# Where the feed-forward weights are made: ahead of the first batch, or behind the first and second embedding

## The chip, the core and the metric

The kernel runs as one program on one core of one Trainium2 chip. The metric is the device time of one execution in microseconds (us); the median of three executions is compared. TensorE is called PE here, VectorE DVE, ScalarE ACT, GpSimd POOL, and SP is the engine that issues most DMAs.

## The reference, cut to what matters

64 images and 64 texts are embedded, mixed by a selective scan, and sent through a feed-forward part. The sequence is 196 image patches and 128 text tokens, 192 channels wide.

```python
h = conv16x16(x) + conv_b + pos_emb                      # (64, 196, 192)
h = concat([h, emb[rosa(x_txt)]], axis=1)                # (64, 324, 192)
h = h + mamba(layernorm(h))     # w_in, silu, w_x, w_dt, softplus, scan, gate, w_out, norm, gamma, beta
h = h + ffn(layernorm(h))

# the feed-forward part; its weights are scaled by coefficients first
for i, e in enumerate([96, 144, 192]):
    for j, r in enumerate([2, 3, 4]):
        a = alpha_e[i] * alpha_r[j]
        C0 += a * outer(h_idx < r * e, d_idx < e);  c0b += a * (h_idx < r * e)
        C1 += a * outer(d_idx < e, h_idx < r * e);  c1b += a * (d_idx < e)
W0, b0, W1, b1 = w_fc * C0, b_fc * c0b, w_proj * C1, b_proj * c1b
out = new_gelu(h @ W0.T + b0) @ W1.T + b1
```

`rosa` finds for each text position the longest suffix that occurred before and predicts the token that followed it; the embedding row of that token is used.

## The kernel before

**Preparation.** Ahead of the first batch the kernel loads all weights (SP, lines 357 to 365, and POOL, lines 485 to 490). DVE computes the suffix match of all 64 texts at once (lines 919 to 927, two rounds of four instructions on 128x4096 elements). It then goes on through a chain in which each instruction waits for the one before (`link` adds one to the semaphore `dve_prep` and waits for it). The chain is, in this order:

- the coefficients `coef` (L934), the three rows `G` of the coefficient masks (L935, L938), and the scaling of `w0`, the first feed-forward weight (L943 to L948);
- the table of text rows, `rows_f` (L951 to L958), behind the DMA of line 368, which brings the upper half of `best` to the lower partitions;
- PE meanwhile turns `G` from a row into columns with 36 matmuls of one column (L761), and then transposes `rows_f` (L765);
- DVE copies the columns (L962) and scales `b0`, `w1` and `b1` (L964 to L973), makes the diagonal matrices `d_diag` (L976), adds the bias to `pos` (L978), copies `row_table` (L981), and turns `A` into decay rates (L984).

At the end of the chain `dve_prep` is at `ALL_DVE`. PE, ACT, POOL and SP each wait for `ALL_DVE` before they start the steps.

**Steps.** Each engine runs the same list of steps: `EMBED`, `PRE`, `FIRST`, `SECOND`, a loop over 30 pairs of steps, and four steps that drain the pipeline. A step handles several batches at once, in 16 units j: the batch two ahead is embedded (front: image convolution L865, item P0; text gather on POOL, L559 and L564; norm; projection "M", L807), the next one has its scan prepared (ahead: X0 L842, D, Z, `dt` and `u`, both sent through DRAM and read back replicated), the current one is scanned (drive L539 on POOL, decay L636 on ACT, scan L1004 and weigh L1014 on DVE, sums L788 and L789 on PE), and the one behind goes through the feed-forward part. `EMBED` has only a front. `PRE` has a front and an ahead. `FIRST` is the first step with a scan, and `SECOND` the first with a feed-forward part, so that `w0`, `b0`, `w1` and `b1` are first read in `SECOND`. Within a step the order on each engine is written out by hand, by the `if j == ...` lines. In `EMBED` and `PRE` DVE does only the embedding:

```python
def embed():                                   # unit j == 7
    wait(dve, h_posted, s.batch.count(1, 1))
    bank = wait_filled(dve, s, "P0")
    nc.vector.tensor_tensor(h[:, f.par, 0:2, :], bank[...], pos[:], ALU.add)    # L1031
    wait_drained(dve, s, "P0")
    moments(f, 0, h[:, f.par], (txt_copied, f.count(1, 1)))                     # L994, L997
```

`big` holds `dt_rep`, `u_rep`, `dBx` and `prod`; the last 4 of its 16 pieces are `prod`, first written by DVE in `FIRST`. `y_ps` is the PSUM tensor of the sums, first written by PE in `FIRST` at j == 1. `gT` is the buffer of the feed-forward part's hidden layer; the preparation uses it as scratch.

Of the kernel before, what the change touches and what calls it, by code (L numbers as in the profile page):

```python
# [7 lines left out]
ALU = mybir.AluOpType  # L8
ACT = mybir.ActivationFunctionType
AX = mybir.AxisListType  # L10

P = 128
# [3 lines left out]
EMBED_CHOICES = (96, 144, 192)  # L16
RATIO_CHOICES = (2, 3, 4)
# [3 lines left out]
SLOWEST = -1e-25  # L21
# [18 lines left out]
CHUNKS = 4  # L40
# [4 lines left out]
DRIVES = 4  # L45
PRODS = 4
# [54 lines left out]
def build(nc, img_d, txt_d, convw_d, convb_d, pos_d, posid_d, emb_d, win_d, wx_d, wdt_d, bdt_d, alog_d, dskip_d,  # L101
# [3 lines left out]
    NTOK, C = out_d.shape[1:]  # L105
    DI, NS = alog_d.shape
    R = wdt_d.shape[0]
    H = wfcT_d.shape[1]
# [3 lines left out]
    KD = DI // P  # L112
    KH = H // P
    CH = C // 2
# [11 lines left out]
    with ExitStack() as ctx:  # L126
# [7 lines left out]
        y_ps = ctx.enter_context(nc.psum_tensor("y_ps", [P, 2, BANK], F32))  # L134
        work = [ctx.enter_context(nc.psum_tensor(f"work{i}", [P, BANK], F32)) for i in range(WORK)]
# [18 lines left out]
        b1 = sb("b1", [P, C])  # L154
# [184 lines left out]
        g_cols = small[:, 20:20 + 3 * KH].rearrange("p (i m) -> p i m", i=3)  # L339
        c1 = small[:, 40:43]  # L340
        far = small[:, 44:44 + NE_BLOCKS]
        G = bcr[:, :, :, :, :].rearrange("p a b q t -> p (a b q t)")[:, 0:3 * H].rearrange("p (i h) -> p i h", i=3)
        convb = res[:, 0, :]

        block = ctx.enter_context(nc.Block())
# [126 lines left out]
        def _(pool):  # L472
# [69 lines left out]

            def step(s):
                f, a, b, c = s.batch.plus(2), s.batch.plus(1), s.batch, s.batch.plus(-1)
                for j in range(UNITS):
                    n = j + DRIVES - 1
                    if n < UNITS:
# [67 lines left out]
        def _(act):  # L615
# [30 lines left out]
            def step(s):  # L646
                f, a, c = s.batch.plus(2), s.batch.plus(1), s.batch.plus(-1)

                def gates(of, item, first, names):
                    for m in names:  # L650
                        bank = wait_filled(act, s, f"{item}{m}")
                        nc.scalar.activation(xz[:, of.par, first + m, :], bank[:, 0:NTOK], ACT.Copy)\  # L652
                            .then_inc(drains(s, f"{item}{m}"), 1)

                def hidden(names):
                    for m in names:
                        bank = wait_filled(act, s, f"F{m}")
                        nc.scalar.activation(gT[:, m, :], bank[:, 0:NTOK], ACT.Identity, bias=b0[:, m:m + 1])\  # L658
                            .then_inc(drains(s, f"F{m}"), 1)
# [94 lines left out]
        @block.tensor  # L754
        def _(pe):

            pe.wait_ge(dve_prep, G_READY)
            pe.wait_ge(pool_prep, POOL_CONST)
            for i in range(3):
                for m in range(KH):  # L760
                    last = nc.tensor.matmul(work[0][:, i * KH + m:i * KH + m + 1], G[0:1, i, m * P:(m + 1) * P],  # L761
                                            ones[0:1, :], start=True, stop=True)
            last.then_inc(pe_prep, 1)
            pe.wait_ge(dve_prep, ROWS_READY)
            nc.tensor.transpose(work[1][:, 0:64], rows_f[0:64, :], ident[0:64, 0:64]).then_inc(pe_prep, 1)  # L765
            pe.wait_ge(act_prep, ACT_CONST)
# [27 lines left out]
            def step(s):  # L794
# [38 lines left out]
                for j in range(UNITS):  # L833
                    if j == 0 and s.behind:
                        sums(c, UNITS - 1)
                    if j > 0 and s.scan:
                        sums(s.batch, j - 1)
                    if j == 0 and s.ahead:
# [57 lines left out]
                    if j == 14 and s.behind:  # L896
                        bank, full = begin(s, "G1")
                        to_tokens((2,), bank, gT, w1, KH).then_inc(full, 1)

            run(pe, step)  # L900

        @block.vector
        def _(dve):
            prep = [0]

            def link(ins):
                ins.then_inc(dve_prep, 1)
                prep[0] += 1
                dve.wait_ge(dve_prep, prep[0])
# [19 lines left out]
            dve.wait_ge(weights_in, WEIGHTS)  # L929
            dve.wait_ge(vectors_in, VECTORS)  # L930
            dve.wait_ge(pool_prep, POOL_CONST)

            for i in range(3):
                link(nc.vector.tensor_scalar(coef[:, i, :], alpha_r, alpha_e[:, i:i + 1], None, ALU.mult))  # L934
            link(nc.vector.memset(G, 0.0))  # L935
            for i, e in enumerate(EMBED_CHOICES):
                for j, r in enumerate(RATIO_CHOICES):
                    link(nc.vector.tensor_scalar(G[:, i, 0:r * e], G[:, i, 0:r * e], coef[:, i, j:j + 1], None,  # L938
                                                 ALU.add))
            assert prep[0] == G_READY  # L940

            scr = gT[:, :, :].rearrange("p m t -> p (m t)")[:, 0:H]
            link(nc.vector.scalar_tensor_tensor(scr[0:CH, :], G[0:CH, 1, :], half_mask[0:CH, :], G[0:CH, 2, :],  # L943
                                                ALU.mult, ALU.add))
            link(nc.vector.tensor_tensor(w0[:, 1, :], w0[:, 1, :], scr[0:CH, :], ALU.mult))
            link(nc.vector.tensor_tensor(scr[0:CH, :], G[0:CH, 0, :], G[0:CH, 1, :], ALU.add))
            link(nc.vector.tensor_tensor(scr[0:CH, :], scr[0:CH, :], G[0:CH, 2, :], ALU.add))
            link(nc.vector.tensor_tensor(w0[:, 0, :], w0[:, 0, :], scr[0:CH, :], ALU.mult))  # L948
            dve.wait_ge(top_in, 16)
            low = slice(0, 64)  # L950
            link(nc.vector.tensor_tensor(best[low, 0, :], best[low, 0, :], best[low, 1, :], ALU.max))  # L951

            link(nc.vector.tensor_copy(best_i[low, :], best[low, 0, :]))
            link(nc.vector.tensor_scalar(best_i[low, :], best_i[low, :], NTXT - 1, None, ALU.bitwise_and))
            link(nc.vector.tensor_tensor(rows_f[low, :], best_i[low, :], row_base[low, :], ALU.add))
# [3 lines left out]
            assert prep[0] == ROWS_READY  # L959

            dve.wait_ge(pe_prep, 1)
            link(nc.vector.tensor_copy(g_cols, work[0][:, 0:3 * KH].rearrange("p (i m) -> p i m", i=3)))  # L962
            for i in (1, 0):
                link(nc.vector.tensor_tensor(g_cols[:, i, :], g_cols[:, i, :], g_cols[:, i + 1, :], ALU.add))  # L964
            link(nc.vector.tensor_tensor(b0[:], b0[:], g_cols[:, 0, :], ALU.mult))
            link(nc.vector.tensor_reduce(c1, coef, AX.X, ALU.add))
            for i in (1, 0):
                link(nc.vector.tensor_tensor(c1[:, i:i + 1], c1[:, i:i + 1], c1[:, i + 1:i + 2], ALU.add))
            lo = 0
            for i, e in enumerate(EMBED_CHOICES):  # L970
                link(nc.vector.tensor_tensor(w1[:, :, lo:e], w1[:, :, lo:e],
                                             g_cols[:, i, :, None].broadcast_to([P, KH, e - lo]), ALU.mult))
                link(nc.vector.tensor_scalar(b1[:, lo:e], b1[:, lo:e], c1[:, i:i + 1], None, ALU.mult))  # L973
                lo = e
            for k in range(KD):
                link(nc.vector.tensor_scalar(d_diag[:, k, :], ident[:], d_skip[:, k:k + 1], None, ALU.mult))  # L976
            dve.wait_ge(pos_in, 48)
            link(nc.vector.tensor_tensor(pos[:], pos[:], convb[:, None, :].broadcast_to([P, 2, C]), ALU.add))  # L978

            dve.wait_ge(pe_prep, 2)  # L980
            link(nc.vector.tensor_copy(row_table[:], work[1][:, 0:64]))  # L981

            dve.wait_ge(act_prep, 1)
            link(nc.vector.tensor_scalar(A[:], A[:], -1.0, SLOWEST, ALU.mult, ALU.min))  # L984
            assert prep[0] == ALL_DVE

            for q in range(2):
                nc.vector.memset(obuf[0:1, q, 2, 0:1], 0.0).then_inc(out_stored[q], 1)
# [36 lines left out]
            def step(s):  # L1025
# [39 lines left out]
                for j in range(UNITS):  # L1065
# [16 lines left out]
                    if s.scan:  # L1082
                        weigh(s.batch, j)

            run(dve, step)


# [3 lines left out]
PLACES = 3  # L1091
ACT_CONST = 3
TOPS = 1 + 2 * 4 + 2
G_READY = TOPS + 3 + 1 + 9
ROWS_READY = G_READY + 5 + 6
ALL_DVE = ROWS_READY + 17 + 2


# [39 lines left out]
```

## Time and profile before

| | us |
|---|---|
| median of 3 executions | 4306.86 |
| lowest and highest of the 3 | 4303.36, 4318.04 |
| the profiled execution, its own time | 4311.07 |
| span of its profile | 4309.3 |
| busy: PE, DVE, ACT, POOL | 3703.7, 3839.4, 3336.9, 3742.7 |
| mean granted clock of PE | 0.899 |

The span runs from the first to the last instruction of the profiled execution. Times in the views count from the start of the span. The clock is a share of the full 2.4 GHz; it has two levels, 1.00 and 0.50 (1.2 GHz), and values between are means over a stretch.

### The profile page before, as it was taken

The page shows a single profiled execution, that of the slowest core. Times are in us where ns is not written, and L with a number is a line of the kernel's source. Part 1 is how long each engine was busy: PE and PEld are TensorE (multiplying, and loading weights), DVE is VectorE, ACT ScalarE, POOL GpSimd, SP SyncE. Part 2 cuts the span into 40 slices and gives each one's busy share as a digit, 9 for nine tenths or more (in the row PEclk, how much of TensorE's full clock was granted, in tenths as well). Part 3 has the DMA queues.
Part 4 walks back from the last instruction along what each step waited for, and adds up shares of the span by engine and source line. Part 5 has one row for each costly group of instructions (what it writes and reads, how often), then busy time and mean ns, then how long its engine had stood idle before and what let it go on. Part 6 is the DMA issues. An engine that isn't in the chain of part 4 may idle for free.

```text
span 4309.3 us, 67837 instructions
## 1 busy us (share of the span) xinstructions
PE 3703.7 (86%) x18213; PEld 2259.4 (52%) x18213; DVE 3839.4 (89%) x3768; ACT 3336.9 (77%) x6023; POOL 3742.7 (87%) x2786
## 2 busy tenths in 40 slices
PE   2688988888888889889889888888899889888886
PEld 2345555555555555555555555555555555555554
DVE  6699999999999999989989999999989989989985
ACT  1588788788787887887887788887888887887874
POOL 3698898898898899889898899899899888899884
PEclk9699899999999998988988999989988988989987
DMA  2323323323323333333323333332332332333330
GB/s 56 132 94 119 126 95 113 128 96 110 128 98 108 128 102 104 128 102 104 128 99 107 128 100 106 128 103 103 128 110 96 128 108 98 128 102 104 122 104 11
DMA packets 187985, 464.60 MB, mean 108 GB/s; under 512 B 23701, under 2 KB 97236, under 8 KB 187952
## 3 DMA queue, kind: packets, MB, share of 16 engines
q1 hardware_dynamic: 182352, 463.54, 31.9%
q0 software_dynamic: 5600, 0.67, 0.1%
q8 instruction: 14, 0.23, 0.0%
q14 instruction: 19, 0.16, 0.0%
HBM read 388.14 MB, written 82.18 MB: 109 GB/s over the span
## 4 chain that ended last, share of the span: by engine, by line
PE 26%; DVE 22%; issue 19%; POOL 15%; ACT 12%; DMA 5%; DVEq 1%; POOLq 0%; ACTq 0%; SPq 0%
DVE states L1004 14%; PE work L807 13%; POOL big L539 8%; PE y_ps L789 6%; ACT states L636 5%; DMA big<-u_blocks 3%; PE work L865 2%; DVE big L1014 2%; DMA u_blocks<-u 2%; DVE stats L994 2%; POOL corr L590 1%; ACT L740 1%; POOL rstd L524 1%; PE y_ps L788 1%; PE y_ps L829 1%
## 5 line engine op out<-in xcount | busy, mean ns | idle before, releaser
L539 POOL TENSOR_TENSOR big<-big,bcr 128x972 f32<-128x972 f32 x1024 | 2296.1, 2259 | 269.9 <-DMA big<-u_blocks 203.7
L1004 DVE TENSOR_TENSOR_SCAN states<-states,big 128x972 f32<-128x972 f32 x1024 | 2235.2, 2183 | 270.0 <-ACT states L636 146.7
L636 ACT ACTIVATE states<-big,A 128x324 f32<-128x324 f32 x3072 | 1464.0, 524 | 228.3 <-DVE big L1014 217.1
L1014 DVE TENSOR_TENSOR big<-states,bcr 128x972 f32<-128x972 f32 x1024 | 1192.7, 1165 | 80.4
L789 PE MATMUL y_ps<-big,fold 128*32 128x324 f32 x6144 | 915.2, 472 | 213.4 <-DVE big L1014 212.3
L807 PE MATMUL work<-xT,w_in 96*128 96x324 f32 x1536 | 641.3, 567 | 155.3 <-ACT xz L652 153.4
L807 PEld LDWEIGHTS work<-xT,w_in 96*128 96x128 f32 x1536 | 342.1, 237 | 439.7 <-issue 192.7
L789 PEld LDWEIGHTS y_ps<-big,fold 128*32 128x32 f32 x6144 | 182.4, 110 | 669.8 <-DVE big L1014 357.6
L807 PE MATMUL work<-x2T,w 96*128 96x324 f32 x1536 | 471.9, 451 | 13.2 <-ACT gT L658 12.1
L807 PEld LDWEIGHTS work<-x2T,w 96*128 96x128 f32 x1536 | 277.6, 190 | 211.3 <-issue 83.3
L829 PEld LDWEIGHTS y_ps<-w,gT 128*128 128x128 f32 x1536 | 354.7, 252 | 25.9 <-issue 12.3
L829 PE MATMUL y_ps<-w,gT 128*128 128x192 f32 x1536 | 357.8, 406 | 6.8 <-ACT gT L739 6.8
L800 PEld LDWEIGHTS work<-ident 128*128 128x128 f32 x2048 | 251.8, 197 | 145.6 <-ACT xz L652 73.6
L800 PE MATMUL work<-ident 128*128 128x128 f32 x2048 | 288.6, 291 | 39.3 <-ACT xz L652 38.8
L652 ACT ACTIVATE xz<-work 128x324 f32<-128x324 f32 x384 | 161.4, 438 | 169.9 <-PE work L807 167.9
L865 PEld LDWEIGHTS work<-convw,img 128*128 128x128 f32 x1536 | 262.4, 199 | 53.8 <-issue 53.8
L865 PE MATMUL work<-convw,img 128*128 128x192 f32 x1536 | 281.0, 342 | 6.0 <-issue 6.0
L658 ACT ACTIVATE gT<-work,b 128x324 f32<-128x324 f32 x384 | 198.5, 525 | 107.2 <-PE work L807 103.7
L676 ACT ACTIVATE th<-work,b_dt 128x324 f32<-128x324 f32 x192 | 101.9, 530 | 190.5 <-PE work L814 185.9
L643 ACT ACTIVATE xn<-res,shift,rstd 128x192 f32<-128x192 f32 x384 | 181.2, 536 | 31.4 <-POOL shift L528 30.5
L788 PE MATMUL y_ps<-xz,d_diag 128*128 128x324 f32 x384 | 174.9, 541 | 8.2 <-DVE big L1014 8.2
L821 PE MATMUL work<-ident,xn 98*96 98x98 f32 (+1 forms) x768 | 111.6, 270 | 80.8 <-ACT xn L643 60.3
(131 smaller groups left out, 4625.1 us busy)
## 6 DMA issues: line engine op xcount, KB each, us to landing
big<-dt_blocks SPq DMA_DIRECT2D x256, 486.0 KB, 8.3
big<-u_blocks SPq DMA_DIRECT2D x256, 486.0 KB, 7.0
bcr<-bc_rows SPq DMA_DIRECT2D x128, 648.0 KB, 5.0
img<-img_dram SPq DMA_DIRECT2D x64, 588.0 KB, 3.7
u_blocks<-u SPq DMA_DIRECT2D x192, 162.0 KB
dt_blocks<-dt SPq DMA_DIRECT2D x192, 161.5 KB
out_dram<-obuf SPq DMA_DIRECT2D x64, 147.0 KB
out_dram<-obuf SPq DMA_DIRECT2D x64, 96.0 KB
```

Of the source, the lines that this page charges most:

```text
L539: nc.gpsimd.tensor_tensor(rows3(dBx[:, r, :]), rows3(u_rep[:, chunk, :]), bcr[:, b.par, 0, q, None, :].broadcast_to([P, ROWS, NTOK]), ALU. ...
L636: last = nc.scalar.activation(states[:, buf, t], dt_rep[:, chunk, t], ACT.Exp, scale=A[:, e, q:q + 1])
L643: nc.scalar.activation(out[:, t, :], x[:, t, :], ACT.Identity, bias=shift[:, which, t:t + 1], scale=rstd[:, which, t:t + 1]).then_inc(done, 1)
L658: nc.scalar.activation(gT[:, m, :], bank[:, 0:NTOK], ACT.Identity, bias=b0[:, m:m + 1])\
L788: nc.tensor.matmul(y, d_diag[:, k, :], xz[:, b.par, k, :], start=True, stop=False)
L789: last = nc.tensor.matmul(y[BLOCK * i:BLOCK * i + BLOCK, :], fold[:], prod[:, j % PRODS, r * NTOK:(r + 1) * NTOK], start=False, stop=(q == ...
L800: nc.tensor.matmul(bank[:, 0:P], ident[:], ident[:], start=True, stop=True)
L807: last = nc.tensor.matmul(bank[:, 0:NTOK], weights[:, k, n0:n0 + P], x[:, k, :], start=(k == 0), stop=(k == 1))
L829: last = nc.tensor.matmul(bank[:, i * C:(i + 1) * C], x[:, k, t0:t0 + P], weights[:, k, :], start=(k == 0), stop=(k == n - 1))
L865: last = nc.tensor.matmul(bank[:, t * C:(t + 1) * C], img[:, f.par, t0:t0 + P], convw[:, k, :], start=(k == 0), stop=(k == KT - 1))
L1004: nc.vector.tensor_tensor_scan(states[:, buf, 0:UNIT], states[:, buf, 0:UNIT], dBx[:, j % DRIVES, :], 0.0, ALU.mult, ALU.add).then_inc(sca ...
L1014: nc.vector.tensor_tensor(rows3(prod[:, r, :]), rows3(states[:, buf, 0:UNIT]), bcr[:, b.par, 1, q, None, :].broadcast_to([P, ROWS, NTOK]), ...
```

## The change

The order of the preparation is changed. `d_diag`, `pos` and `A` come first, then the row table, and `ALL_DVE` is reached behind the copy of `row_table`. Everything that makes the feed-forward weights becomes two functions. DVE calls `hidden_weights` at the end of the step `EMBED` and `last_weights` at the end of the step `PRE`. PE runs the 36 matmuls on `G` at the end of its own `PRE`, into `y_ps` in place of `work[0]`. `G` lies in the pieces of `prod` in place of `bcr`. New waits for `FFN_READY` stand on PE in `FIRST` at j == 1, and on POOL and ACT in `SECOND`. The instructions themselves are the same.

```diff
-        G = bcr[:, :, :, :, :].rearrange("p a b q t -> p (a b q t)")[:, 0:3 * H].rearrange("p (i h) -> p i h", i=3)
+        G = piece(2 * CHUNKS + DRIVES, PRODS)[:, 0:3 * H].rearrange("p (i h) -> p i h", i=3)
...
@@ POOL, step
+                if s is SECOND:
+                    pool.wait_ge(dve_prep, FFN_READY)
@@ ACT, step
+                if s is SECOND:
+                    act.wait_ge(dve_prep, FFN_READY)
@@ PE, preparation
-            pe.wait_ge(dve_prep, G_READY)
             pe.wait_ge(pool_prep, POOL_CONST)
-            for i in range(3):
-                for m in range(KH):
-                    last = nc.tensor.matmul(work[0][:, i * KH + m:i * KH + m + 1], G[0:1, i, m * P:(m + 1) * P],
-                                            ones[0:1, :], start=True, stop=True)
-            last.then_inc(pe_prep, 1)
             pe.wait_ge(dve_prep, ROWS_READY)
             nc.tensor.transpose(work[1][:, 0:64], rows_f[0:64, :], ident[0:64, 0:64]).then_inc(pe_prep, 1)
@@ PE, step
+                    if j == 1 and s is FIRST:
+                        pe.wait_ge(dve_prep, FFN_READY)
                     if j > 0 and s.scan:
                         sums(s.batch, j - 1)
...
+                if s is PRE:
+                    pe.wait_ge(dve_prep, G_READY)
+                    for i in range(3):
+                        for m in range(KH):
+                            last = nc.tensor.matmul(y_ps[:, 0, i * KH + m:i * KH + m + 1], G[0:1, i, m * P:(m + 1) * P],
+                                                    ones[0:1, :], start=True, stop=True)
+                    last.then_inc(pe_prep, 1)
@@ DVE, preparation
-            (coef, G, scr and w0: 18 instructions, to hidden_weights; the columns, b0, c1, w1, b1: 13, to last_weights)
+            for k in range(KD):
+                link(nc.vector.tensor_scalar(d_diag[:, k, :], ident[:], d_skip[:, k:k + 1], None, ALU.mult))
+            dve.wait_ge(pos_in, 48)
+            link(nc.vector.tensor_tensor(pos[:], pos[:], convb[:, None, :].broadcast_to([P, 2, C]), ALU.add))
+            dve.wait_ge(act_prep, 1)
+            link(nc.vector.tensor_scalar(A[:], A[:], -1.0, SLOWEST, ALU.mult, ALU.min))
             dve.wait_ge(top_in, 16)
...
             dve.wait_ge(pe_prep, 1)
             link(nc.vector.tensor_copy(row_table[:], work[1][:, 0:64]))
             assert prep[0] == ALL_DVE
+            def hidden_weights():
+                for i in range(3):
+                    link(nc.vector.tensor_scalar(coef[:, i, :], alpha_r, alpha_e[:, i:i + 1], None, ALU.mult))
+                link(nc.vector.memset(G, 0.0))
+                for i, e in enumerate(EMBED_CHOICES):
+                    for j, r in enumerate(RATIO_CHOICES):
+                        link(nc.vector.tensor_scalar(G[:, i, 0:r * e], G[:, i, 0:r * e], coef[:, i, j:j + 1], None,
+                                                     ALU.add))
+                assert prep[0] == G_READY
+                ...  (scr, w0: 5 instructions)
+            def last_weights():
+                dve.wait_ge(pe_prep, 2)
+                link(nc.vector.tensor_copy(g_cols, y_ps[:, 0, 0:3 * KH].rearrange("p (i m) -> p i m", i=3)))
+                ...  (g_cols, b0, c1, w1, b1: 12 instructions)
+                assert prep[0] == FFN_READY
@@ DVE, step, behind the 16 units
+                if s is EMBED:
+                    hidden_weights()
+                if s is PRE:
+                    last_weights()
```

## Rows read from the trace of the kernel before

**Rows 1.** Costliest groups: busy, mean ns of one | idle before them, its releaser.
```profile
L539 POOL TENSOR_TENSOR big<-big,bcr 128x972 f32<-128x972 f32 x1024 | 2296.1, 2259 | 269.9 <-DMA big<-u_blocks 203.7
L1004 DVE TENSOR_TENSOR_SCAN states<-states,big 128x972 f32<-128x972 f32 x1024 | 2235.2, 2183 | 270.0 <-ACT states L636 146.7
```

**Rows 2.** Chain of waits that ends at 260 us: start, length, what.
```profile
62.74 7.83 PE work L761 x36
70.58 0.30 PE work L765
70.87 5.96 issue
76.83 5.99 PE work L865 x24
...
86.34 0.20 POOL shift L528
...
141.40 8.88 POOL big L539 x4
```

**Rows 3.** Timeline of the preparation: start, length, instruction, idle time before it and releaser.
```profile
8.77 2.74 SPq L365 DMA_DIRECT2D A<-a_log_dram  x1
...
54.77 0.29 DVE L927 TENSOR_TENSOR xn<-xn 128x128 f32<-128x128 f32 x1
...
55.09 0.76 DVE L934 TENSOR_SCALAR small<-small 128x3 f32<-128x3 f32 x3
...
58.41 4.28 DVE L938 TENSOR_SCALAR bcr<-bcr,small 128x192 f32<-128x192 f32 x9
...
67.73 0.28 DVE L951 TENSOR_TENSOR xn<-xn 64x128 f32<-64x128 f32 x1
...
69.12 0.28 DVE L958 TENSOR_TENSOR h_post<-h_post,x_post 64x128 f32<-64x128 f32 x1
...
70.51 0.37 PE L765 MATMUL work<-ident,h_post 64*128 64x64 f32 x1
70.68 0.18 DVE L962 COPY small<-work 128x18 f32<-128x18 f32 x1 [1.28 <-PE work L761]
...
74.73 0.93 DVE L976 TENSOR_SCALAR d_diag<-ident,d_skip 128x128 f32<-128x128 f32 x3
...
76.29 0.22 DVE L981 CAST row_table<-work 128x64 int32<-128x64 f32 x1
...
76.80 0.18 POOL L554 COPY txt_row<-row_table 128x1 int32<-128x1 int32 x1 [48.22 <-DVE A L984]
```

**Rows 4.** DMA issues from 50 to 140 us: KB each, median us to landing.
```profile
xn<-xn SPq DMA_DIRECT2D x1, 32.0 KB, 1.8
```

**Rows 5.** Timeline of the steps EMBED, PRE and the start of FIRST, same columns.
```profile
84.35 0.31 DVE L997 BATCH_NORM_AGGREGATE mv<-stats 128x2 f32<-128x6 f32 x3
...
115.29 0.56 DVE L1031 TENSOR_TENSOR h<-work,pos 128x384 f32<-128x384 f32 x1 [30.63 <-PE work L865]
...
129.59 0.44 PE L807 MATMUL work<-xT,w_in 96*128 96x324 f32 x1
...
142.73 3.58 PE L842 MATMUL work<-xz,w_rows 128*112 128x324 f32 x6 [12.71 <-ACT xz L746]
...
143.79 2.19 DVE L1004 TENSOR_TENSOR_SCAN states<-states,big 128x972 f32<-128x972 f32 x1 [26.67 <-POOL big L539]
```

**Rows 6.** Single lines: duration ns min/median/max, first and last start us, forms.
```profile
L761 PE MATMUL work<-small,bcr x36: 347/347/367, 62.7 to 70.2; 1*128 1x1 f32 x36
L865 PE MATMUL work<-convw,img x3: 527/528/661, 76.8 to 77.6; 128*128 128x192 f32 x3
L865 PE MATMUL work<-convw,img x7: 326/326/326, 81.5 to 82.5; 128*128 128x192 f32 x7
```

**Rows 7.** POOL's norm and drive over the whole span, same columns.
```profile
L524 POOL TENSOR_TENSOR rstd<-veps,minus_half x192: 878/883/902, 85.3 to 4279.4; 128x3 f32<-128x3 f32 x192
L539 POOL TENSOR_TENSOR big<-big,bcr x1024: 2222/2257/2320, 141.4 to 4248.5; 128x972 f32<-128x972 f32 x171
```

More of the change, by code:

```diff
@@ L931, in _ @@
             dve.wait_ge(pool_prep, POOL_CONST)
[L933 to L948, printed above, removed]
+            for k in range(KD):
[4 more added lines that the diff above has]
+            link(nc.vector.tensor_scalar(A[:], A[:], -1.0, SLOWEST, ALU.mult, ALU.min))
             dve.wait_ge(top_in, 16)
@@ L961, in _ @@
             dve.wait_ge(pe_prep, 1)
[L962 to L976, printed above, removed]
@@ L977, in _ @@
-            dve.wait_ge(pos_in, 48)
-            link(nc.vector.tensor_tensor(pos[:], pos[:], convb[:, None, :].broadcast_to([P, 2, C]), ALU.add))
-            dve.wait_ge(pe_prep, 2)
             link(nc.vector.tensor_copy(row_table[:], work[1][:, 0:64]))
-            dve.wait_ge(act_prep, 1)
-            link(nc.vector.tensor_scalar(A[:], A[:], -1.0, SLOWEST, ALU.mult, ALU.min))
             assert prep[0] == ALL_DVE
+            def hidden_weights():
[7 more added lines that the diff above has]
+                assert prep[0] == G_READY
+                scr = gT[:, :, :].rearrange("p m t -> p (m t)")[:, 0:H]
+                link(nc.vector.scalar_tensor_tensor(scr[0:CH, :], G[0:CH, 1, :], half_mask[0:CH, :], G[0:CH, 2, :],
+                                                    ALU.mult, ALU.add))
+                link(nc.vector.tensor_tensor(w0[:, 1, :], w0[:, 1, :], scr[0:CH, :], ALU.mult))
+                link(nc.vector.tensor_tensor(scr[0:CH, :], G[0:CH, 0, :], G[0:CH, 1, :], ALU.add))
+                link(nc.vector.tensor_tensor(scr[0:CH, :], scr[0:CH, :], G[0:CH, 2, :], ALU.add))
+                link(nc.vector.tensor_tensor(w0[:, 0, :], w0[:, 0, :], scr[0:CH, :], ALU.mult))
@@ new lines, in last_weights @@
+            def last_weights():
+                dve.wait_ge(pe_prep, 2)
+                link(nc.vector.tensor_copy(g_cols, y_ps[:, 0, 0:3 * KH].rearrange("p (i m) -> p i m", i=3)))
+                for i in (1, 0):
+                    link(nc.vector.tensor_tensor(g_cols[:, i, :], g_cols[:, i, :], g_cols[:, i + 1, :], ALU.add))
+                link(nc.vector.tensor_tensor(b0[:], b0[:], g_cols[:, 0, :], ALU.mult))
+                link(nc.vector.tensor_reduce(c1, coef, AX.X, ALU.add))
+                for i in (1, 0):
+                    link(nc.vector.tensor_tensor(c1[:, i:i + 1], c1[:, i:i + 1], c1[:, i + 1:i + 2], ALU.add))
+                lo = 0
+                for i, e in enumerate(EMBED_CHOICES):
+                    link(nc.vector.tensor_tensor(w1[:, :, lo:e], w1[:, :, lo:e],
+                                                 g_cols[:, i, :, None].broadcast_to([P, KH, e - lo]), ALU.mult))
+                    link(nc.vector.tensor_scalar(b1[:, lo:e], b1[:, lo:e], c1[:, i:i + 1], None, ALU.mult))
+                    lo = e
+                assert prep[0] == FFN_READY
@@ L1093 @@
 TOPS = 1 + 2 * 4 + 2
-G_READY = TOPS + 3 + 1 + 9
-ROWS_READY = G_READY + 5 + 6
-ALL_DVE = ROWS_READY + 17 + 2
+ROWS_READY = TOPS + 5 + 6
+ALL_DVE = ROWS_READY + 1
+G_READY = ALL_DVE + 3 + 1 + 9
+FFN_READY = G_READY + 5 + 1 + 2 + 1 + 1 + 2 + 6
 def kernel(x, x_txt, L0_tok_conv_w, L0_tok_conv_b, L0_tok_pos_table, L0_txt_emb, L0_attn_W_in, L0_attn_W_x,
```

## The prediction, made before the changed kernel had run

> **What bounds the kernel now.** I read four views in this order. The list of the costliest groups comes first: POOL's drive and DVE's scan, 1024 instructions each, fill 2296.1 and 2235.2 us [rows 1]. They belong to the steps, and the change leaves them alone. So the question is what happens ahead of the first scan. That is answered by the chain of waits up to 260 us. It goes through DVE's match, through DVE's preparation to PE's 36 matmuls on `G`, through the transpose, and then shows 5.96 us named "issue" on PE [rows 2]. The timeline of the same stretch says what PE waited for in these 5.96 us: DVE was still working through L962 to L984, and PE, POOL and ACT all begin within 0.1 us of `ALL_DVE`; POOL had been idle for 48.22 us until then [rows 3]. The reader should see that from 54.77 to 76.80 us nothing but the preparation runs, one engine at a time, and that the whole pipeline of steps hangs behind it. Last I read the timeline of EMBED and PRE for DVE and PE: DVE is idle there for 30.63 and 26.67 us, PE for 12.71 us ahead of the X0 of FIRST [rows 5].
>
> **What leaves the chain.** All times are those of the profiled execution. The preparation of before runs from 55.09 (L934) to 76.80 us (first instruction of POOL), 21.71 us [rows 3]. Three parts of it are moved:
> - L934 to L948, from 55.09 to 67.73: 12.64 us (`hidden_weights`);
> - L962 to L973, from 70.68 to 74.73: 4.05 us (`last_weights`);
> - the wait for PE's matmuls on `G`, 1.28 us ahead of L962 [rows 3].
>
> **What is left.** L976 and L978, from 74.73 to 76.29, take 1.56 us. L981 and L984 with the signal to the other engines take 76.80 - 76.29 = 0.51 us. L951 to L958 take from 67.73 to 69.40, 1.67 us [rows 3]. The transpose L765 takes 0.37 us and is now waited for; with 0.08 us for the two signals (two gaps of about 0.04 us, an estimate from the 0.05 us between the end of L938, 58.41 + 4.28 = 62.69, and PE's first matmul at 62.74 [rows 2, 3]) it is 0.45 us. That is 1.56 + 0.51 + 1.67 + 0.45 = 4.19 us.
>
> One wait can appear. The DMA of line 368 brings half of the match results to other partitions. It lands 1.8 us after its issue [rows 4], which was 55.08 us, and before the change it had 12.64 us to do so. Now DVE has L976, L978 and L984 beside it, 1.56 us and half of the 0.51, 1.81 us. The DMA would be done at 56.88, DVE at 56.90. I take 0.1 us. The bounds are 0 and 0.5 us, the latter if the time counts from the end of the issue.
>
> Thus `ALL_DVE` comes at 55.09 + 4.19 + 0.1 = 59.38 us in place of 76.80: **17.4 us** earlier. The ends from this part are 17.0 and 17.5.
>
> **Where the moved work goes.** I give times on the clock of before; subtract 17.4 for the changed kernel.
> - `hidden_weights` starts when DVE has done the norm sums of EMBED (L997, 84.35 + 0.31 = 84.66) and takes 12.64 us, until 97.3. DVE's next work is L1031 at 115.29, for which it idled 30.63 us [rows 5]. There are 18.0 us to spare, so it costs nothing. Behind it in DVE's queue stands only that embedding of PRE. The cover would be gone if it took more than 30 us.
> - The 36 matmuls on `G` start on PE behind the last M projection of PRE, which ends at 130.03, and take 7.83 us [rows 2, 5], until 137.9. `G` is ready since about 93. Behind them in PE's queue is the X0 of FIRST, which waits for ACT until 142.73 [rows 5]: 4.8 us to spare.
> - `last_weights` waits for them and takes 4.05 us, until 142.0. Behind it in DVE's queue is the first scan, which waited for POOL's first drive until 143.79 [rows 5]. **1.7 us to spare**: this is the tightest place of the change. Each us by which the chain M, `G`, `last_weights` is later than this beyond 1.7 us delays the first scan by one. Not all of that would reach the end, as POOL runs four drives on its own from 141.40 to 150.28 [rows 2] and needs DVE's scan only for the fifth.
> - The waits for `FFN_READY`: PE's one at j == 1 of FIRST stands in front of sums that wait for DVE's first weigh anyway; those of POOL and ACT stand a step later. They cost the instruction itself, three times some 0.04 us, at nothing on the path. I take 0; the ends are 0 and 0.1 us.
> - `G` in the pieces of `prod` and its columns in `y_ps`: other addresses, same shapes. Nothing writes there before FIRST. I take 0.
>
> **Two costs beside the sum.** DVE's moved work now lies beside POOL's work. The norm of EMBED on POOL is in the chain from 84.66 (end of L997) to 86.54, 1.9 us [rows 2, 5]. Over the span the same L524 took 878 to 902 ns, and the drive 2222 to 2320 ns, whether DVE was busy beside them or not [rows 7]. So I price it at 0, at most 0.1 us.
> The Trainium skill speaks against the change here: in "GPSIMD Engine Reference", section "Key points", POOL shares its SBUF interfaces with DVE and contends with DVE instructions that have two SBUF inputs or run in a 2-port mode. Were POOL's 1.9 us doubled by it, the time would be 1.9 us longer; the spread of rows 7 speaks against it.
>
> PE's clock: the 36 matmuls used to run ahead of the convolution of EMBED and could have raised PE's clock for it. The trace says no. They kept 347 ns from first to last, and the convolution behind them began with 527 ns per matmul and came to 326 ns only later [rows 6]. So their removal leaves the convolution as it was. If it ran at the slow rate to its end, at three starts per us as in its first [rows 6] in place of 5.99 us for all 24 [rows 2], it would take 8.0 us: the loss is bounded by 2 us, and the gain, at the fast rate from the start (24 at about 0.17 us, 4.2 us), by 1.8 us.
> The Trainium skill has in "TensorE: Matmul & The Clock Gate", section "Part 1", that the throttled clock is the default and activity releases it. [...]
>
> **The sum.** 17.4 us leave the chain, 0 come back. From there on every engine follows its neighbours, and nothing that is timed from outside sets a start, so the shift goes through to the end. The profiled execution has 4311.07 us; it becomes 4293.7 us. It lies 4.2 us above the median of the three runs, 4306.86, which becomes 4289.5. I forecast **4290 us** for the median. Its own range is 4284 to 4297: the pricing ends (16.9 to 17.5), the 2 us of the clock, and a median that wanders by some 4 us, as the runs shown are 4303.36 to 4318.04. The same measure says what can be told from no change: about 0.3%, 13 us.
>
> **Rivals.**
> 1. The hand-over is tighter than thought, and the first scan becomes late. For: only 1.7 us to spare, and the M projection before it may shift with PE's clock. If each of the 36 matmuls took its listed 0.347 us in place of its share of 7.83 us, 0.218, they would take 12.5 us, 4.7 more; 3.0 us of it go beyond the 1.7. Against: the 36 are measured as a block, 62.74 to 70.57 [rows 2, 6]. Time 4289.5 + 3.0 = 4292.5; if M were 3.4 us later besides, 4296.
> 2. The gain ends in a wait that doesn't shift. It would have to be a transfer that EMBED or PRE needs and that was already late. For: the text gather takes POOL two DMAs one after the other. Against: they hang on the row table, which is earlier by the same 17.4 us, and the weights, which hang on nothing of this, were issued by 8.77 + 2.74 = 11.5 us, the last of them behind the images [rows 3]. Time 4307, if the whole gain goes.
> 3. Slower. The loop of 30 pairs of steps settles into another pattern: PE's granted clock falls and rises with the gaps between the steps (mean 0.899), and the extra waits and the other timing of FIRST and SECOND could make each gap a little longer. It decides from 17.4 us / 60 steps = 0.29 us per step. For: executions of the same code differ by 14.7 us, so that the loop can move by 0.24 us per step. Against: the loop's own instructions and their order are the same, and a difference in the first steps should die out. At 0.5 us per step it costs 30 us: 4289.5 + 30 = 4319.
>
> **Chances.** Forecast 0.78, rival 1 0.10, rival 2 0.06, rival 3 0.06. The range goes to 4281 below and to 4302 above, so that it takes in rival 1 and the wandering of the median, and leaves out rivals 2 and 3 and a little of the tails. Faster by over 0.3% needs less than 4294: nearly nine in ten of the forecast's own case, that is 0.69, most of rival 1, 0.07, and a bit of others, 0.77 in all. Within 0.3%: 0.17. Slower: 0.06.
>
> **What would show it.** Right: `ALL_DVE` and the first txt_row of POOL at 59.4 us; DVE's L1031 of PRE waiting for PE and not behind its own work; the `G` matmuls in a gap of PE between the last M and X0; the first scan at 126.4 us, still released by POOL's drive; the step's period in the loop unchanged. Wrong: DVE waiting for line 368's DMA by more than 0.5 us; the first scan released by DVE's own `last_weights` or later than 128; a first drive that starts less than 15 us earlier; a loop that is longer by 0.2 us or more per step.

## The result, and the profile after

| | before | after |
|---|---|---|
| median of 11 executions, us | 4314.71 | 4301.34 |
| lowest and highest, us | 4303.36, 4325.16 | 4285.48, 4308.17 |
| profiled execution, span, us | 4311.07, 4309.3 | 4307.64, 4305.9 |
| mean granted clock of PE | 0.899 | 0.895 |

The ratio of after to before is 0.9963, with a 95% interval from 0.9949 to 0.9977: faster by 16 us, between 10 and 22. The forecast gain of 17.4 us lies inside. The forecast for the median itself was 4290 us, and 4301.34 is 11 us above it, just inside the upper end of its range, 4302. It was reckoned from a median of three executions of before, 4306.86; eleven executions gave 4314.71, so 7.9 of the 11 us are the scatter of before and not the change. The two profiled executions differ by only 3.4 us, less than the first steps alone give; why, stands further down.

The preparation of the changed kernel, timeline of DVE, PE and POOL (start, length, instruction, idle time before it and its releaser):

```profile
54.71 0.29 DVE L937 TENSOR_TENSOR xn<-xn 128x128 f32<-128x128 f32 x1
...
55.03 0.93 DVE L943 TENSOR_SCALAR d_diag<-ident,d_skip 128x128 f32<-128x128 f32 x3
...
56.87 0.28 DVE L951 TENSOR_TENSOR xn<-xn 64x128 f32<-64x128 f32 x1
...
58.69 0.34 PE L764 MATMUL work<-ident,h_post 64*128 64x64 f32 x1 [58.69 <-DVE h_post L957]
59.13 0.23 DVE L961 CAST row_table<-work 128x64 int32<-128x64 f32 x1 [0.59 <-PE work L764]
...
59.43 0.18 POOL L556 COPY txt_row<-row_table 128x1 int32<-128x1 int32 x1 [30.91 <-DVE row_table L961]
```

POOL's first instruction was at 76.80 us before [rows 3] and is at 59.43 now, 17.37 us earlier; the sum said 59.38. DVE had no wait for the DMA of line 368.

The hand-over to the first scan, same kernel and view:

```profile
97.92 0.56 DVE L1045 TENSOR_TENSOR h<-work,pos 128x384 f32<-128x384 f32 x1 [18.11 <-PE work L866]
...
107.29 6.82 PE L806 MATMUL work<-xT,w_in 96*128 96x324 f32 x12 [0.57 <-ACT xT L676]
...
114.04 7.83 PE L906 MATMUL y_ps<-small,big 1*128 1x1 f32 x36
...
121.91 0.18 DVE L985 COPY small<-y_ps 128x18 f32<-128x18 f32 x1 [22.17 <-PE y_ps L906]
...
123.31 0.76 DVE L994 TENSOR_TENSOR w<-w,small 128x576 f32<-128x576 f32 x1
123.79 9.21 POOL L539 TENSOR_TENSOR big<-big,bcr 128x972 f32<-128x972 f32 x4 [15.38 <-DMA big<-u_blocks]
...
124.10 2.17 DVE L996 TENSOR_SCALAR b<-b,small 128x96 f32<-128x96 f32 x1
...
126.31 2.41 DVE L994 TENSOR_TENSOR w<-w,small 128x288 f32<-128x288 f32 x1
...
128.75 2.10 DVE L996 TENSOR_SCALAR b<-b,small 128x48 f32<-128x48 f32 x1
130.89 2.42 DVE L994 TENSOR_TENSOR w<-w,small 128x288 f32<-128x288 f32 x1
...
133.35 0.27 DVE L996 TENSOR_SCALAR b<-b,small 128x48 f32<-128x48 f32 x1
133.66 2.19 DVE L1018 TENSOR_TENSOR_SCAN states<-states,big 128x972 f32<-128x972 f32 x1
```

The lines to look at are the scalings of `w1` (L994) and `b1` (L996). Two of the six show what they cost alone: the first, 0.76 us for 576 columns of `w1`, and the last, 0.27 us for 48 of `b1`. Between 124.10 and 133.31, while POOL's four drives run (123.79 to 133.00), a scaling of 96 columns takes 2.17 us, one of 48 takes 2.10, one of 288 takes 2.41. Each starts where the one before ended and no idle time is shown: the wait stands inside the instruction. `last_weights` takes 11.7 us in place of 4.05, and the first scan starts at 133.66, behind DVE's own work, and not near 126, where POOL's first drive would have released it. Both are signs that the prediction had named for being wrong. It was at 143.79 before [rows 5], so 10.1 of the 17.4 us have arrived there.

### The profile page after: what moved, and what is told of

It is laid out like the page before. It is cut to its first block, busy times and chain, and to the rows that moved or that the text cites. A ratio compares the mean times of both kernels' runs of the same rounds, so it can differ in the third digit from the quotient of the medians.

```text
span 4305.9 us, 67840 instructions
## 1 busy us (share of the span) xinstructions
PE 3717.3 (86%) x18213; PEld 2275.7 (53%) x18213; DVE 3847.1 (89%) x3768; ACT 3340.6 (78%) x6023; POOL 3744.3 (87%) x2786
## 4 chain that ended last, share of the span: by engine, by line
PE 33%; DVE 22%; issue 17%; ACT 14%; POOL 9%; DMA 4%; DVEq 1%; POOLq 0%; ACTq 0%; SPq 0%
PE work L806 15%; DVE states L1018 14%; PE y_ps L788 8%; ACT states L638 6%; POOL big L539 5%; PE work L866 4%; DVE big L1028 3%; DMA big<-u_blocks 2%; PE y_ps L787 2%; ACT xn L645 2%; DMA u_blocks<-u 2%; ACT L745 1%; PE y_ps L828 1%; PE work L820 1%; DVE stats L1008 1%
## 5 line engine op out<-in xcount | busy, mean ns | idle before, releaser
L592 POOL TENSOR_TENSOR corr<-th,corr 128x972 f32<-128x972 f32 x64 | 144.1, 2251 | 43.3 <-ACT corr L727 43.3
```

## The experiments

Two theories for the long scalings. **A**: a DVE instruction that reads two SBUF tensors, or a tensor_scalar from SBUF to SBUF, is held until POOL's running instruction ends. **B**: the DMAs that replicate `u` and `dt` just then, or anything beside the drives, make DVE slow. The trace of the changed kernel already speaks against the DMAs. The stretches of the first and the last held scaling (stretch, its length, DVE busy and its instructions, PEclk, DMA share, GB/s):

```profile
124.10:126.27 2.17, 2.17 (x1) 0.50 1.01 344
130.89:133.31 2.42, 2.42 (x1) 0.60 0.00 0
```

The last one took 2.42 us with no DMA moving anything. The runs below vary the operands.

**First group: out of the way, and one operand moved.** `e1_g_early` moves PE's matmuls on `G` to the idle stretch ahead of the transposes T of PRE:

```diff
+                    if j == 7 and s is PRE:
+                        pe.wait_ge(dve_prep, G_READY)
+                        ...  (the same 36 matmuls)
-                if s is PRE:
-                    pe.wait_ge(dve_prep, G_READY)
-                    ...
```

> PE's 36 matmuls on G moved from the end of PRE to j == 7 of PRE, behind the last Z projection and ahead of the T transposes. Theory A (VectorE's w1 and b1 scalings are held while GpSimd's four drives run, because both want the same SBUF access): the matmuls end near 106.8 us, last_weights runs from about 107 to 111 us (up to 2 us longer if it meets GpSimd's u product), no drive runs then, each scaling takes 0.25 to 0.8 us, and the first scan starts near 126.3 us in place of 133.7; time about 5 us below the changed kernel. Theory B (the scalings are slow because the DMAs that replicate u and dt load SBUF): the same, since those DMAs start only at 111 us, so this run doesn't tell A from B, but shows whether the 7.3 us come back. Rival C (the scan is late for another reason, such as scale's wait or the code): the first scan stays at 133 us.

Its timeline of DVE and POOL:

```profile
105.70 0.98 DVE L986 TENSOR_TENSOR small<-small 128x6 f32<-128x6 f32 x2
...
106.53 2.27 POOL L608 TENSOR_TENSOR u<-xz,dt 128x972 f32<-128x972 f32 x1
...
106.71 2.12 DVE L987 TENSOR_TENSOR b<-b,small 128x6 f32<-128x6 f32 x1
...
109.45 0.76 DVE L993 TENSOR_TENSOR w<-w,small 128x576 f32<-128x576 f32 x1
110.25 0.27 DVE L995 TENSOR_SCALAR b<-b,small 128x96 f32<-128x96 f32 x1
...
126.71 2.19 DVE L1017 TENSOR_TENSOR_SCAN states<-states,big 128x972 f32<-128x972 f32 x1 [14.63 <-POOL big L539]
```

The scan starts at 126.71, 17.1 us ahead of before, released by the drive again. This run also speaks on the theories, which it was not made for: DVE's scaling of `b0`, six columns wide, took 2.12 us in place of 0.17 and ended at 108.83, with POOL's product for `u` (106.53 + 2.27 = 108.80). No drive and no replicating DMA was running; the DMA share of that stretch is 0.11. Time 4300.06 us (5 executions) against 4312.84 on its chip, ratio 0.9960 (0.9945 to 0.9975).

`e2_psum_both` scales `w1` and `b1` with the second operand from PSUM, `e3_psum_w1` only `w1`, and `e4_no_last_scaling` leaves both scalings out, so that these two weights stay unscaled:

```diff
+                link(nc.vector.tensor_copy(y_ps[:, 0, 20:20 + 3 * KH].rearrange(...), g_cols))     # e2, e3
+                link(nc.vector.tensor_copy(y_ps[:, 0, 40:43], c1))                                 # e2
-                    link(nc.vector.tensor_tensor(w1[:, :, lo:e], w1[:, :, lo:e], g_cols[...], ALU.mult))
-                    link(nc.vector.tensor_scalar(b1[:, lo:e], b1[:, lo:e], c1[:, i:i + 1], None, ALU.mult))
+                    link(nc.vector.tensor_tensor(w1[:, :, lo:e], w1[:, :, lo:e], cols[...], ALU.mult))          # e2, e3
+                    link(nc.vector.tensor_tensor(b1[:, lo:e], b1[:, lo:e], c1_ps[:, i:i + 1]..., ALU.mult))     # e2
```

> The changed kernel with the columns of G and c1 copied to PSUM, and w1 and b1 scaled by tensor_tensor with the second input from PSUM, so that VectorE reads only one SBUF tensor per instruction. Same place, beside the drives and the DMAs. Theory A: the scalings take 0.25 to 0.8 us each again, last_weights ends near 126.3 us and the first scan starts by 126.5 us. Theory B (DMA load): the scalings still take 2.1 to 2.4 us each and the first scan starts near 133.7 us.

> As the run before, but only w1 has its second input in PSUM; b1 stays a tensor_scalar from SBUF to SBUF with one tensor input. Theory A1 (both two SBUF tensor inputs and a tensor_scalar from SBUF are held): the w1 scalings take 0.46 to 0.8 us, two of the three b1 scalings about 2 us, first scan near 129 to 131 us. Theory A2 (only two SBUF tensor inputs are held; b1's 2.17 us was a knock-on): all short, first scan by 126.5 us. Theory B: 133.7 us.

> Leaves out the six scalings of w1 and b1 (so the feed-forward weights and bias are unscaled). Theories A and B both: last_weights ends near 123.3 us, the first scan starts near 126.2 us, released by GpSimd's first drive, and the four drives take 8.9 us in place of 9.21. Rival C (late for another reason): 133 us.

| | M of PRE, us | G matmuls, us | last_weights | drives from | first scan | time, one execution |
|---|---|---|---|---|---|---|
| after | 6.82 | 7.83 | 121.91 to 133.62 | 123.79 | 133.66 | 4307.64 |
| e2 | 5.42 | 6.11 | 119.26 to 123.57 | 124.52 | 126.94 | 4290.93 |
| e3 | 5.40 | 6.13 | 119.14 to 123.36 | 124.53 | 126.94 | 4287.34 |
| e4 | 5.37 | 6.16 | 117.41 to 118.77 | 122.75 | 125.16 | 4304.13 |

The scan is early in all three, as theory A said, but they don't bear on A and B: PE did M and `G` 3.1 us faster in them, so `last_weights` was over before the drives began. What they do show is that PE alone can decide whether the two meet. The windows of M and of `G` in `e2_psum_both` (stretch, its length, PE busy and its instructions, PEclk, DMA share, GB/s):

```profile
107.70:113.10 5.40, 5.33 (x12) 0.64 0.25 76
113.10:119.20 6.10, 6.10 (x37) 0.66 0.75 230
```

In E4 the drives and the scan came 1.8 us ahead of those of E2 and E3, and DVE's embedding of PRE, long before the place of the edit, was as early (96.50 against 98.52 and 98.38). So much the first steps wander by themselves.

**Second group: the meeting forced.** PE does the 36 matmuls twice, and `last_weights` starts beside the drives for certain:

```diff
-                    for i in range(3):
+                    for i in 2 * list(range(3)):
```

> The changed kernel with PE's 36 matmuls on G run twice at the end of PRE (the second pass writes the same columns again), so that last_weights starts about 7.8 us later, at 127 to 130 us, in the middle of GpSimd's four drives (124 to 133). Its w1 scalings read two SBUF tensors, its b1 scalings are tensor_scalar from SBUF. Theory A (a VectorE instruction of either kind is held until GpSimd's running drive ends): up to the end of the fourth drive nearly every instruction of two SBUF inputs or in the tensor_scalar form takes 1 to 2.4 us, and from then on each takes its 0.17 to 0.8 us; first scan near 135 to 137 us. Theory B (the DMAs that replicate u and dt hold them; those are over by 129 us): short instructions from about 127 us on, first scan near 132 us.

> The same delay, with w1 and b1 scaled from PSUM columns. Theory A: the six scalings take 0.2 to 0.8 us beside the drives; only the short instructions on small with two SBUF inputs (the additions of the columns, b0, c1) are held, so the first scan is 2 to 4 us later than in the run before only if those fall on drives, else earlier: near 133 us. Theory B: as in the run before, every one alike.

> The same delay, only w1 from PSUM, b1 by tensor_scalar from SBUF. Theory A1 (both kinds held): b1's scalings that fall beside a drive take 1 to 2.2 us, w1's 0.45 to 0.8. Theory A2 (only two SBUF inputs are held, the b1 times of the changed kernel were a knock-on): b1's take 0.25 us.

> The changed kernel itself, once more. In the two kernels with PSUM operands PE ended its G matmuls near 119.2 us, ahead of the drives, and in the changed kernel's own profile at 121.9, since the M projection of PRE took 6.82 us there. If that is the phase of PE's clock and not the code, this run has the G matmuls end between 119 and 122.5 us, and the first scan follows: 126 to 127 us where last_weights ends before the drives begin (124.3), 129 to 134 us where it doesn't. If it is the code, it ends at 121.9 and the scan starts at 133.7 again.

DVE and POOL of `e5_late_sbuf`:

```profile
121.78 8.84 POOL L539 TENSOR_TENSOR big<-big,bcr 128x972 f32<-128x972 f32 x4 [15.78 <-DMA big<-u_blocks]
...
127.22 0.18 DVE L985 COPY small<-y_ps 128x18 f32<-128x18 f32 x1 [29.92 <-PE y_ps L906]
127.43 3.21 DVE L987 TENSOR_TENSOR small<-small 128x6 f32<-128x6 f32 x2
130.68 0.17 DVE L988 TENSOR_TENSOR b<-b,small 128x6 f32<-128x6 f32 x1
...
132.56 0.46 DVE L994 TENSOR_TENSOR w<-w,small 128x288 f32<-128x288 f32 x1
```

The copy that reads PSUM is not held, the two additions of six columns behind it take 3.21 us in place of 0.37, and from the end of the fourth drive (121.78 + 8.84 = 130.62) on everything is short. The first scan was at 134.11, somewhat ahead of the forecast 135 to 137, as only two instructions were still to be held. In `e6_late_psum` and `e7_late_psum_w1` the pair took 4.19 and 4.33 us and the scaling of `b0` 2.15 us in both, the latter in E6 again with no DMA moving anything (share 0.00 from 129.91 to 132.06):

```profile
125.68 4.19 DVE L987 TENSOR_TENSOR small<-small 128x6 f32<-128x6 f32 x2
129.91 2.15 DVE L988 TENSOR_TENSOR b<-b,small 128x6 f32<-128x6 f32 x1
```

The `w1` and `b1` scalings fell behind the drives, so that what these two were made for stayed open. The first scan was at 135.61 in E6, where 133 was expected, and at 137.16 in E7; times 4309.87 and 4295.62. E5's time was 4312.99.

`a1_again`, the changed kernel once more, had M at 6.82 and `G` at 7.83 us again, drives from 122.07, and the first scan at 131.46. The 96-column scaling of `b1`, which took 2.17 us above, began here just before the first drive and took 0.27; the next one, just behind the drive's start, is the first that is held:

```profile
121.96 0.27 DVE L996 TENSOR_SCALAR b<-b,small 128x96 f32<-128x96 f32 x1
122.07 9.31 POOL L539 TENSOR_TENSOR big<-big,bcr 128x972 f32<-128x972 f32 x4 [15.84 <-DMA big<-u_blocks]
...
122.26 2.42 DVE L994 TENSOR_TENSOR w<-w,small 128x288 f32<-128x288 f32 x1
124.72 2.11 DVE L996 TENSOR_SCALAR b<-b,small 128x48 f32<-128x48 f32 x1
```

**Third group: the operand alone, beside the drives.** `e8_late_one_sbuf` has every instruction of `last_weights` read at most one SBUF tensor; `e9_late_ts` differs only by the three `b1` scalings and the copy of `c1` that they no longer need. It decides between A1, by which both forms are held, and A2, by which only the form with two SBUF tensors is.

```diff
+                cols = y_ps[:, 0, 0:3 * KH].rearrange(...);  c1_ps = y_ps[:, 0, 40:43]
-                    link(nc.vector.tensor_tensor(g_cols[:, i, :], g_cols[:, i, :], g_cols[:, i + 1, :], ALU.add))
+                    link(nc.vector.tensor_tensor(g_cols[:, i, :], cols[:, i, :], g_cols[:, i + 1, :], ALU.add))
+                link(nc.vector.tensor_copy(cols, g_cols))
-                link(nc.vector.tensor_tensor(b0[:], b0[:], g_cols[:, 0, :], ALU.mult))
+                link(nc.vector.tensor_tensor(b0[:], b0[:], cols[:, 0, :], ALU.mult))
                 ...  (c1, w1 and, in e8, b1 in the same way)
```

> The changed kernel with the G matmuls twice (last_weights starts near 125 to 127 us, beside GpSimd's drives), and every instruction of last_weights written so that it reads at most one SBUF tensor: the second input of each addition and scaling lies in PSUM, three copies of a few columns are added, 16 instructions in place of 13. Theory A (two SBUF tensor inputs, or tensor_scalar from SBUF to SBUF, are held until GpSimd's drive ends): nothing is held, last_weights takes 4.3 to 4.8 us though it lies wholly beside the drives, against 6.9 to 10 us in the three runs with the same delay, where the first instruction pair alone took 3.2 to 4.3. Theory B (anything on VectorE is slow beside the drives): 8 us or more.

> As the run before, but the three scalings of b1 are tensor_scalar from SBUF to SBUF with one tensor input, as in the changed kernel. Theory A1 (this form is held too): each of the three that begins beside a drive takes 1 to 2.3 us and the next instruction starts when a drive ends; the w1 scalings between them take 0.45 to 0.8. Theory A2 (only two SBUF tensor inputs are held): the three take 0.25 to 0.3 us and last_weights 4.3 to 4.8 us in all.

`e8_late_one_sbuf`:

```profile
122.18 8.88 POOL L539 TENSOR_TENSOR big<-big,bcr 128x972 f32<-128x972 f32 x4 [15.67 <-DMA big<-u_blocks]
...
124.56 0.18 DVE L987 COPY small<-y_ps 128x18 f32<-128x18 f32 x1 [26.77 <-PE y_ps L906]
124.77 0.36 DVE L989 TENSOR_TENSOR small<-y_ps,small 128x6 f32<-128x6 f32 x2
...
126.56 0.76 DVE L999 TENSOR_TENSOR w<-w,y_ps 128x576 f32<-128x576 f32 x1
127.35 0.26 DVE L1001 TENSOR_TENSOR b<-b,y_ps 128x96 f32<-128x96 f32 x1
...
129.09 2.19 DVE L1023 TENSOR_TENSOR_SCAN states<-states,big 128x972 f32<-128x972 f32 x1
```

All 16 instructions lie inside the four drives (122.18 to 131.06) and take 4.5 us together, each what it takes alone. The scan starts at 129.09 although `last_weights` began 2.6 us later than in the changed kernel, where it started at 133.66. Theory B is out. The four drives took 8.88 us here, 8.84 to 8.86 in E5 to E7, where the held instructions were six columns wide, and 9.10 to 9.31 in the three profiles of the changed kernel, where held scalings of 288 columns came in between. In `e9_late_ts` one `b1` scaling began beside the last drive:

```profile
121.87 8.87 POOL L539 TENSOR_TENSOR big<-big,bcr 128x972 f32<-128x972 f32 x4 [15.65 <-DMA big<-u_blocks]
...
129.22 0.75 DVE L998 TENSOR_TENSOR w<-w,y_ps 128x576 f32<-128x576 f32 x1
130.01 1.17 DVE L1000 TENSOR_SCALAR b<-b,small 128x96 f32<-128x96 f32 x1
131.22 0.45 DVE L998 TENSOR_TENSOR w<-w,y_ps 128x288 f32<-128x288 f32 x1
```

1.17 us in place of 0.27: the last drive ended at 130.74, and this scaling at 131.18. So the tensor_scalar with one tensor input is held too (A1); the evidence is this one instruction and those of 2.10 to 2.18 us in the changed kernel. Times 4303.31 (e8) and 4306.39 us (e9), one execution each.

**What it is worth at the end.** The kernel of e1 and the changed kernel, timed on one chip beside 21 executions of before (median 4316.05):

> The kernel with the G matmuls at j == 7 of PRE once more, timed beside the changed kernel on one chip. First scan 17 us earlier than before the change, in every profile, as last_weights lies ahead of the drives. Theory A: 5 us (0.12%) below the changed kernel's mean; the loop scatters by 20 us with PE's clock, so the two medians may come out anywhere within 5 us of that.

> The changed kernel once more, timed beside the run before. First scan at 131 to 134 us where last_weights still runs when the drives begin; ratio to the kernel before 0.995 to 0.998.

| | executions | median, us | ratio to before (95%) | first scan in the profile |
|---|---|---|---|---|
| changed kernel, a2 | 12 | 4296.01 | 0.9958 (0.9941 to 0.9974) | 133.25 |
| G matmuls early, e1b | 10 | 4291.99 | 0.9956 (0.9936 to 0.9976) | 124.01 |

By the ratios the two can't be told apart. But each execution comes with its mean granted clock, and the time goes with it: before from 4297.31 us at 0.907 to 4325.99 at 0.890, the changed kernel from 4286.41 at 0.903 to 4311.22 at 0.891. One line fitted through the 43 executions, with one offset for each kernel, has a slope of 1.55 us per 0.001 and leaves a scatter of 2.3 us in place of 7 to 8.5. At one clock (0.896) before takes 4317.1 us, the changed kernel 4300.5 and e1b 4297.9: gains of 16.6 us (95%: 15.0 to 18.2) and 19.2 us (17.5 to 20.9), and e1b is faster than the changed kernel by 2.6 us (0.7 to 4.5). It is the version to keep. The fit was made after the runs, and it shows that clock and time go together, not which of them sets the other. It has one test outside itself: with the same slope the five executions of `e1_g_early` lie 19.4 us below the nine of before on their chip.

## Why the prediction was right, and which step failed

**`ALL_DVE` 17.4 us earlier: right.** 59.43 against 76.80 us; forecast 59.38. The idle PE time of 5.96 us was indeed a wait for DVE.

**`hidden_weights` for nothing: right.** DVE went idle for 18.11 us ahead of L1045; forecast 18.0. Its rows take 12.6 us from start to end, as before. Of POOL only the short norm and the text gather ran beside it, and L524 of the norm took 0.89 us as before.

**The hand-over for nothing, 1.7 us to spare: failed, and this is the step.** Two terms were off. The PE term: M took 6.82 us in all three profiles of the changed kernel and 5.31 in that of before, so `G` ended at 121.87 in place of 120.5. The granted clock says why. The windows of M and of `G` in the changed kernel (stretch, its length, PE busy and its instructions, PEclk, DMA share, GB/s):

```profile
107.30:114.10 6.80, 6.80 (x13) 0.50 0.32 87
114.10:121.90 7.80, 7.77 (x37) 0.50 0.83 281
```

The same view of M in the kernel before:

```profile
124.70:130.00 5.30, 5.28 (x12) 0.65 0.25 77
```

The changed kernel's PE stayed at 1.2 GHz through both; before's M had part of its time at 2.4 GHz. It isn't the change that decides this: in the eleven profiles in which PE does the same up to M (the changed kernel's three and E2 to E9), M took 5.3 to 5.4 us in six and 6.82 in five. A later PE alone would have been harmless: 121.91 + 4.05 = 125.96, and the first drive ends at about 126.05. The DVE term: 4.05 us for `last_weights` was read from a stretch in which POOL stood still. Its end already overlapped the drives in my own plan (124.6 against a first drive at 124.0), and I priced what DVE and POOL do to each other by the spread of POOL's rows, "whether DVE was busy beside them or not" [rows 7]. That reading was wrong twice. POOL's side shows little of it: the four drives lengthened by 0.2 to 0.4 us, while DVE lost 7.7 us, 11.7 in place of 4.05. And DVE was never busy with the forms in question beside those rows: in the steps each of its instructions with two inputs reads one of them from PSUM, as the scan and the weighing read `states`, there is no tensor_scalar, and e8 shows that an input from PSUM isn't held.

One stretch of the kernel before did show the meeting, and it is in none of the rows that I priced from. While DVE has an instruction with two SBUF inputs, POOL runs four small ones on 128x32 elements (the last line has the shortest, the median and the longest of the four in ns):

```profile
18.33 4.42 DVE L923 SCALAR_TENSOR_TENSOR big<-big 128x4096 f32<-128x4096 f32 x1
18.71 5.18 POOL L497 TENSOR_SCALAR_AFFINE_SELECT fold<-fold 128x32 f32<-128x32 f32 x4
...
L497 POOL TENSOR_SCALAR_AFFINE_SELECT fold<-fold x4: 212/212/4115, 18.7 to 23.7; 128x32 f32<-128x32 f32 x4
```

The first of the four began at 18.71, behind DVE's, and took 4.12 us, until DVE's was done (18.33 + 4.42 = 22.75); the other three took 0.21. There POOL came second and POOL was held.

The Trainium skill has this in "SBUF — State Buffer", section "SBUF: two separate sides": DVE, with two SBUF inputs against a GpSimd instruction that reads SBUF, or in a 2-port mode, and GpSimd share a pair of ports as an exclusive lock; whichever starts first has it for its whole instruction, and the other is blocked. This case's traces agree both ways, with 0.17 us become 2.12 for six columns on DVE and 0.21 become 4.12 on POOL. I had weighed only "GPSIMD Engine Reference", as a doubling of POOL's time, and thus on the wrong engine.

**Rival 1** had the right place and the wrong cause: it priced a later PE, 3 to 6.5 us. Rival 2, a wait that doesn't shift, isn't there: POOL's first drive came at 123.79, 17.6 us earlier than before, and PE's X0 of FIRST at 125.11, 17.6 us earlier too.

**What of it reached the end.** The first scan of the changed kernel was early by 10.1, 12.3 and 10.5 us in its three profiles, not by 17.4. What came of that later can be read from the first scan of the later batches (us; 16 scans are a batch):

| | first batch | second | ninth |
|---|---|---|---|
| before, one profile | 143.79 | 203.50 | 654.45 |
| changed kernel, three profiles | 133.66, 131.46, 133.25 | 191.42, 189.27, 190.92 | 642.25, 640.04, 641.57 |
| e1, two profiles | 126.71, 124.01 | 186.41, 184.03 | 637.48, 636.20 |

In its first profile the changed kernel was 12.1 us ahead at the second batch, so that 2 of the lost 7.3 us came back within one step: POOL's fifth drive waited only 0.45 us for the late scan and came at 136.00, 16.6 us earlier than before. The mean distance between the changed kernel and e1 is 7.4 us at the first batch, 5.3 at the second and 4.4 at the ninth. Behind it the profiles of one code drift apart by more than that: at the 33rd batch the changed kernel is between 7 and 20 us ahead of before and e1 between 10 and 20. At the end, at equal clock, the two differ by 2.6 us, and the interval, 0.7 to 4.5, takes in the 4.4. Whether any of it is lost on the way isn't shown.

**The size at the end: close, but not for the reasons of the sum.** Forecast 17.4, measured 16.6 at equal clock. A lead of 12.2 to 14.4 us at the ninth batch and a gain of 16.6 at the end don't add up by themselves. A fast start of before's one profile is not the reason: its first drive came at 141.40, that is 124.0 with the 17.4 taken off, and in the thirteen other profiles the first drive came between 121.59 and 124.82. So the forecast's total came out close although one of its steps cost several us at the first scan. Where the rest of the gain comes from stays open, and as far as these runs show, the closeness is in part luck.

**The 3.4 us between the two profiled spans** are no contradiction. The changed kernel was still 12.2 us ahead at the ninth batch; 8.8 went in what follows. The mean clocks of the two executions were 0.899 and 0.895: at 1.55 us per 0.001 that is 6 us, and the rest is little more than the 2.3 us of scatter. Rival 3, a loop longer by 0.2 us or more per step, would take 12 us or more from the gain; at equal clock 16.6 us are there, so it isn't seen.

**Removing the matmuls ahead of the convolution: right.** It took 5.94 us after and 5.99 before [rows 2].

## What to carry to other kernels

Before small DVE work is put beside GpSimd work, look at its operands: here an instruction with two SBUF tensors, or a tensor_scalar from SBUF to SBUF, waited for the end of GpSimd's tensor_tensor, however few columns it had, while a tensor_tensor with one operand in PSUM did not. Read contention on both engines, look also in the preparation for a stretch where such a pair has already met, and take a duration only from a stretch with the same neighbours; a wait inside an instruction shows no idle time and only a longer duration. Moved work that waits for PE wants a slot whose slack holds at PE's slow clock too, and a comparison of a few us in 4300 wants the granted clock beside each time.

## What the runs showed of the hardware that was not expected

- The hold goes both ways, and who starts second waits: a POOL instruction of 128x32 elements took 4.12 us behind a DVE instruction with two SBUF inputs and 0.21 alone.
- Held DVE instructions and POOL's drives took turns, one for one: in the changed kernel four held scalings beside four drives, each 2.1 to 2.4 us long, hardly depending on their own size (48 to 288 columns).
- A DVE instruction of 128x6 elements took 2.12 us beside a POOL product and 0.17 alone; with one operand in PSUM it took 0.16 beside the drives.
- Not every POOL instruction did this: beside POOL's indirect DMAs (1.15 us to issue) `hidden_weights`' nine tensor_scalars took 4.32 us in all, and 4.28 alone.
- The 36 one-column matmuls took 7.83 us at a granted clock of 0.50 or 6.1 at 0.66, and the M projection ahead of them 6.82 at 0.50 or 5.4 at 0.64, from run to run with the same code before them. In the changed kernel PE was busy for 14.57 of the 14.60 us of both, and the granted clock stayed at 0.50.
- The scatter of this kernel, up to 29 us among executions of one code, goes with PE's clock: 1.55 us per 0.001 of the mean granted clock, with 2.3 us left.
